# Embedding, pair products and a two-layer head on 8 cores: weight transfers of 64 rows by all columns, and a tail without GpSimd

**Trace summary.** The page is one execution under the profiler, slowest core; times in us unless marked ns, Lnnn a source line. Parts: engine busy times, 40 slices in busy tenths (PEclk is TensorE's granted clock), DMA queues, the critical chain, the costliest instruction groups (busy, mean ns, idle before and its releaser), DMA issues.

```text
span 82.7 us, 907 instructions; the slowest of 8 cores (79.8 to 82.7 us)
## 1 busy us (share of the span) xinstructions
PE 68.0 (82%) x284; PEld 45.9 (55%) x284; DVE 52.5 (64%) x100; ACT 43.8 (53%) x73; POOL 32.4 (39%) x33
## 2 busy tenths in 40 slices
PE   0599829970699999999999949969998967879990
PEld 0243115320578888888787436445968736548860
DVE  5910006537691978647975866666689999929970
ACT  3322348054835374286397299396799550568001
POOL 0087735346874377068878600000000470090000
PEclk9999999998555999999999999999999999999999
DMA  0998998979889968998999999977799855000000
GB/s 10 121 248 196 334 270 162 271 258 281 164 251 220 281 162 277 300 229 261 326 288 265 325 222 269 315 210 290 208 305 305 324 148 167 0 0 0 0 0 0
DMA packets 5898, 17.08 MB, mean 207 GB/s; under 512 B 1252, under 2 KB 1349, under 8 KB 5894
## 3 DMA queue, kind: packets, MB, share of 16 engines
q1 hardware_dynamic: 5060, 16.17, 65.5%
q0 software_dynamic: 832, 0.85, 7.3%
q10 hardware_dynamic: 2, 0.01, 0.0%
HBM read 17.02 MB, written 0.00 MB: 206 GB/s over the span
## 4 chain that ended last, share of the span: by engine, by line
DMA 51%; DVE 24%; ACT 12%; PE 5%; issue 3%; SPq 2%; ACTq 0%; DVEq 0%
DMA w_raw<-w 51%; DVE w_lo L275 14%; ACT w_hi L444 7%; DVE weighed L593 3%; ACT by_row L469 3%; DVE gram L552 3%; PE side L371 3%; DVE square L574 2%; PE sums L403 2%; SPq L303 1%; DVE tail L567 1%; ACT x_hi L455 1%; PE side L430 1%; DVE x_turned L538 1%; SPq L290 0%
## 5 line engine op out<-in xcount | busy, mean ns | idle before, releaser
L275 DVE TENSOR_TENSOR w_lo<-w_raw,w_hi 128x978 fp32r<-128x978 f32 (+3 forms) x30 | 34.8, 1182 | 24.0 <-ACT w_hi L444 24.0
L444 ACT CAST w_hi<-w_raw 128x1024 fp32r<-128x1024 f32 (+3 forms) x32 | 30.4, 979 | 8.8 <-DMA w_raw<-w 8.7
L331 POOL DMA_INDIRECT z<-emb,idx x24 | 25.3, 1052 | 15.0 <-DMA w_raw<-w 10.4
L403 PE MATMUL sums<-w_hi,x_hi 128*128 128x512 f32 (+3 forms) x60 | 21.3, 431 | 5.1 <-ACT x_hi L455 3.3
L403 PE MATMUL sums<-w_lo,x_hi 128*128 128x512 f32 (+3 forms) x60 | 20.4, 418 | 2.3 <-DVE w_lo L275 1.7
L403 PE MATMUL sums<-w_hi,x_lo 128*128 128x512 f32 (+3 forms) x60 | 19.7, 405 | 0.0
L403 PEld LDWEIGHTS sums<-w_hi,x_hi 128*128 128x128 f32 (+1 forms) x60 | 10.7, 202 | 8.9 <-ACT x_hi L455 4.2
L403 PEld LDWEIGHTS sums<-w_lo,x_hi 128*128 128x128 f32 (+1 forms) x60 | 11.2, 198 | 7.6 <-DVE w_lo L275 4.8
L275 POOL TENSOR_TENSOR w_lo<-w_raw,w_hi 128x1024 fp32r<-128x1024 f32 x2 | 4.4, 2211 | 22.9 <-ACT w_hi L444 22.9
L403 PEld LDWEIGHTS sums<-w_hi,x_lo 128*128 128x128 f32 (+1 forms) x60 | 11.9, 198 | 2.6
L424 PE MATMUL sums<-w_row,ones 1*128 1x512 f32 (+1 forms) x8 | 7.0, 1057 | 3.1 <-DVE ident L524 3.1
(11 more groups left out here) (36 smaller groups left out, 31.8 us busy)
## 6 DMA issues: line engine op xcount, KB each, us to landing
w_raw<-w SPq DMA_DIRECT2D x14, 512.0 KB, 6.5
w_raw<-w SPq DMA_DIRECT2D x14, 489.0 KB, 6.2
w_raw<-w SPq DMA_DIRECT2D x3, 192.0 KB, 3.3
by_row<-w SPq DMA_DIRECT2D x1, 512.0 KB, 5.0
by_row<-w SPq DMA_DIRECT2D x1, 489.0 KB, 8.1
z<-emb,idx POOLq DMA_INDIRECT x24, 5.9
w_raw<-w SPq DMA_DIRECT2D x1, 174.8 KB, 2.4
z_pair<-emb,idx POOLq DMA_INDIRECT x2, 6.0
```

The source lines that it names most:

```text
L275: return compute.tensor_tensor(w_lo[0:rows_of(k), split_slot(k), columns(n)], w_raw[0:rows_of(k), raw_slot(k), columns(n)], w_hi[0:rows_of ...
L331: pool.indirect_dma_start(out=z[:, g, m, :], out_offset=None, in_=emb, in_offset=bass.IndirectOffsetOnAxis(ap=idx[:, at:at + 1], axis=0), ...
L403: last = nc.tensor.matmul(sums[c][:, 0:WIDTH[c]], x[0:rows, k - 1, :], w[0:rows, split_slot(k), COL[c]:COL[c] + WIDTH[c]], start=False, st ...
L444: nc.scalar.copy(w_hi[0:rows_of(k), split_slot(k), columns(n)], w_raw[0:rows_of(k), raw_slot(k), columns(n)]).then_inc(w_hi_done, 1)
```

**Timings so far.**

| | before |
|---|---|
| median of 3 runs | 84.43 us (84.34 to 85.8) |
| profiled execution | 84.48 us |
| its span, slowest core (3) | 82.7 us, granted clock 0.959 |
| its span, fastest core (5) | 79.8 us, granted clock 1.000 |
| PE busy | 68.0 us (82%) |
| DVE busy | 52.5 us (64%) |
| ACT busy | 43.8 us (53%) |
| POOL busy | 32.4 us (39%) |
| HBM read | 17.02 MB, 206 GB/s over the span |
| chain that ended last | DMA 51%, DVE 24%, ACT 12%, PE 5% |

**Reference program.**

```python
# x_dense [1024, 13], x_sparse [1024, 26], emb [26, 6250, 64], w1 [2002, 2002]
sparse_embed = emb_tables[arange(26)[None, :], x_sparse]        # B, 26, 64
z = sparse_embed.reshape(B, 26 * 64)
gram = jnp.einsum('bik,bjk->bij', sparse_embed, sparse_embed)
inner = gram[:, iu, ju]                                         # 325 pairs, i < j
dnn_in = jnp.concatenate([x_dense, z, inner], axis=-1)          # B, 2002
h = jax.nn.relu(dnn_in @ w1 + b1)
out = jax.nn.sigmoid(h @ w2 + b2)
```

**Change tried.** A weight transfer is now 64 rows of a tile by all 2,002 columns (8,008 bytes a row) instead of 128 rows by 1,024 or 978 columns (4,096 or 3,912 bytes a row). The matrix in HBM loses its padding to 2,048 columns and its split into two column halves. Every piece now waits for both halves of its tile. The last tile comes in two transfers (64 and 32 rows) instead of four. GpSimd makes no `w_lo`; VectorE makes them all. Of the four sets of pair products ScalarE reads the last two alone, all four row groups of each, and VectorE reads only the first two. Some steps of the tail move by one piece. Lines that only drop a name are left out.

```diff
--- before.py
+++ after.py
@@ -57,16 +57,15 @@
 SETS = 4
 TENSOR_STEPS = sorted([(0, "T", 0)] + [(n, "P", g) for g, n in enumerate(PAIRS_AT)] +
                       [(22, "G", 0), (22, "G", 1), (23, "G", 2), (23, "G", 3),
-                       (25, "X", 0), (27, "X", 1), (28, "X", 2)], key=lambda step: step[0])
+                       (25, "X", 0), (28, "X", 1), (29, "X", 2)], key=lambda step: step[0])
 SCALAR_STEPS = sorted([(0, "T", 0), (17, "E", 0)] + [(n, "H", g) for g, n in enumerate(TURN_AT)] +
                       [(n, "C", g) for g, n in enumerate(COPY_AT)] +
-                      [(23, "G", 0), (24, "G", 1), (26, "G", 2), (26, "G", 3),
-                       (27, "X", 0), (28, "X", 1), (29, "X", 2)], key=lambda step: step[0])
+                      [(23, "G", 0), (24, "G", 1), (25, "G", 2), (26, "G", 3),
+                       (27, "X", 0), (29, "X", 1), (30, "X", 2)], key=lambda step: step[0])
 VECTOR_STEPS = sorted([(n, kind, g) for g, n in enumerate(TURN_AT) for kind in "DL"] +
-                      [(23, "G", 0), (24, "G", 1), (25, "G", 2), (25, "G", 3), (25, "S", 0),
-                       (26, "X", 0), (27, "S", 1), (28, "X", 1), (29, "X", 2)], key=lambda step: step[0])
-
-POOL_LOW = [26, 28]
+                      [(23, "G", 0), (24, "G", 1), (26, "S", 0), (27, "X", 0),
+                       (28, "S", 1), (28, "X", 1), (30, "X", 2)], key=lambda step: step[0])
+
 SPLIT_AT = 9
 
 
@@ -122,7 +121,7 @@
     x_sparse = nc.dram_tensor("x_sparse", [ROWS, FIELDS], I32, kind="ExternalInput").ap()
     x_dense = nc.dram_tensor("x_dense", [ROWS, DENSE], F32, kind="ExternalInput").ap()
     emb = nc.dram_tensor("emb", [FIELDS * VOCAB, K], F32, kind="ExternalInput").ap()
-    w1 = nc.dram_tensor("w1", [KT, 2, P, HALF_WIDTH], F32, kind="ExternalInput").ap()
+    w1 = nc.dram_tensor("w1", [KT, P, HID], F32, kind="ExternalInput").ap()
     w2 = nc.dram_tensor("w2", [1, HID], F32, kind="ExternalInput").ap()
     b2 = nc.dram_tensor("b2", [1, 1], F32, kind="ExternalInput").ap()
     out = nc.dram_tensor("out", [ROWS, 1], F32, kind="ExternalOutput").ap()
@@ -175,9 +174,8 @@
         w2_copied = sem("w2_copied")
         early_zero = sem("early_zero")
         b2_in = sem("b2_in")
-        w_in_first = [sem(f"w_in_first{h}") for h in range(2)]
-        w_in = [[sem(f"w_in{j}_{h}") for h in range(2)] for j in range(RAW)]
-        w_in_last = [sem(f"w_in_last{c}") for c in range(CHUNKS)]
+        w_in_first = [sem(f"w_in_first_{part}") for part in range(2)]
+        w_in = [[sem(f"w_in{j}_{part}") for part in range(2)] for j in range(RAW)]
         ident_step = sem("ident_step")
         ident_done = sem("ident_done")
         pad_zero = sem("pad_zero")
@@ -201,7 +199,6 @@
         tail_done = sem("tail_done")
         w_hi_done = sem("w_hi_done")
         w_lo_done = sem("w_lo_done")
-        w_lo_pool = sem("w_lo_pool")
         w_used = sem("w_used")
         sum_made = sem("sum_made")
         weighed_done = sem("weighed_done")
@@ -247,14 +244,16 @@
         def split_slot(k):
             return (k - 1) % SPL
 
-        def piece_loaded(engine, n):
-            k, cs = PIECES[n]
+        def half_loaded(engine, m):
+            k, part = divmod(m, 2)
             if k == 0:
-                engine.wait_ge(w_in_first[cs[0] // 2], 16)
-            elif k < KT - 1:
-                engine.wait_ge(w_in[raw_slot(k)][cs[0] // 2], 16 * ((k - 1) // RAW + 1))
+                engine.wait_ge(w_in_first[part], 16)
             else:
-                engine.wait_ge(w_in_last[cs[0]], 16)
+                engine.wait_ge(w_in[raw_slot(k)][part], 16 * ((k - 1) // RAW + 1))
+
+        def tile_loaded(engine, k):
+            half_loaded(engine, 2 * k)
+            half_loaded(engine, 2 * k + 1)
 
 
         def split_so_far(n):
@@ -264,11 +263,7 @@
             engine.wait_ge(w_hi_done, split_so_far(n))
 
         def low_made(engine, n):
-            by_pool = sum(m <= n for m in POOL_LOW)
-            if n in POOL_LOW:
-                engine.wait_ge(w_lo_pool, by_pool)
-            else:
-                engine.wait_ge(w_lo_done, split_so_far(n) - by_pool)
+            engine.wait_ge(w_lo_done, split_so_far(n))
 
         def low_w(compute, n):
             k, _ = PIECES[n]
@@ -288,26 +283,22 @@
         @block.sync
         def _(sp):
             sp.dma_start(idx[:], x_sparse).then_inc(idx_in, 16)
-            for n, (k, cs) in enumerate(PIECES):
-                if n >= IN_FLIGHT:
-                    piece_loaded(sp, n - IN_FLIGHT)
-                if n == SMALL_AT:
+            for m in range(2 * KT):
+                k, part = divmod(m, 2)
+                if m >= IN_FLIGHT:
+                    half_loaded(sp, m - IN_FLIGHT)
+                if m == SMALL_AT:
                     sp.dma_start(tail[:, 0:DENSE], x_dense).then_inc(dense_in, 16)
                     sp.dma_start(bias2[:], b2).then_inc(b2_in, 16)
                 if k > RAW:
 
-                    low_made(sp, PIECE_OF[k - RAW, cs[0]])
-                half, first = divmod(COL[cs[0]], HALF_WIDTH)
-                width = sum(WIDTH[c] for c in cs)
+                    low_made(sp, PIECE_OF[k - RAW, CHUNKS - 1])
+                rows = slice(P // 2 * part, LAST_LOADED if k == KT - 1 and part == 1 else P // 2 * (part + 1))
                 if k == 0:
-                    sp.dma_start(w_first[:, columns(n)], w1[k, half, :, first:first + width]
-                                 ).then_inc(w_in_first[cs[0] // 2], 16)
-                elif k < KT - 1:
-                    sp.dma_start(w_raw[:, raw_slot(k), columns(n)], w1[k, half, :, first:first + width]
-                                 ).then_inc(w_in[raw_slot(k)][cs[0] // 2], 16)
+                    sp.dma_start(w_first[rows, 0:HID], w1[k, rows, :]).then_inc(w_in_first[part], 16)
                 else:
-                    sp.dma_start(w_raw[0:LAST_LOADED, raw_slot(k), columns(n)],
-                                 w1[k, half, 0:LAST_LOADED, first:first + width]).then_inc(w_in_last[cs[0]], 16)
+                    sp.dma_start(w_raw[rows, raw_slot(k), 0:HID], w1[k, rows, :]
+                                 ).then_inc(w_in[raw_slot(k)][part], 16)
             sp.wait_ge(y_done, 1)
             sp.dma_start(out.rearrange("r o -> o r"), y[0:1, :]).then_inc(out_done, 16)
             sp.wait_ge(out_done, 16)
@@ -327,7 +318,7 @@
                     at = 2 + SIDES * g + m
                     if at >= FREE_GATHERS:
 
-                        piece_loaded(pool, FREE_PIECES + 3 * (at - FREE_GATHERS) // 4)
+                        half_loaded(pool, FREE_PIECES + 3 * (at - FREE_GATHERS) // 4)
                     pool.indirect_dma_start(
                         out=z[:, g, m, :], out_offset=None, in_=emb,
                         in_offset=bass.IndirectOffsetOnAxis(ap=idx[:, at:at + 1], axis=0),
@@ -336,9 +327,6 @@
 
             pool.wait_ge(first_used, 1)
             nc.gpsimd.memset(by_row[:, :, :, FIELDS:].rearrange("p t a f -> p (t a) f"), 0.0).then_inc(pad_zero, 1)
-            for n in POOL_LOW:
-                high_made(pool, n)
-                low_w(nc.gpsimd, n).then_inc(w_lo_pool, 1)
 
         @block.tensor
         def _(pe):
@@ -383,7 +371,7 @@
 
                 cs = PIECES[n][1]
                 pe.wait_ge(x_first_done, 1)
-                piece_loaded(pe, n)
+                tile_loaded(pe, 0)
                 for c in cs:
                     pe.wait_ge(w2_copied, c + 1)
                     last = nc.tensor.matmul(sums[c][:, 0:WIDTH[c]], x_first[:], w_first[:, COL[c]:COL[c] + WIDTH[c]],
@@ -440,7 +428,7 @@
                 if k > SPL:
 
                     act.wait_ge(w_used, split_so_far(PIECE_OF[k - SPL, cs[0]]))
-                piece_loaded(act, n)
+                tile_loaded(act, k)
                 nc.scalar.copy(w_hi[0:rows_of(k), split_slot(k), columns(n)],
                                w_raw[0:rows_of(k), raw_slot(k), columns(n)]
                                ).then_inc(w_hi_done, 1)
@@ -472,7 +460,7 @@
 
             def read_pairs(g):
                 act.wait_ge(gram_made, g + 1)
-                for s in (0, 1):
+                for s in (0, 1) if g < 2 else range(SIDES):
                     rows = slice(QUAD * s, QUAD * (s + 1))
                     last = nc.scalar.copy(gram_part(rows, g), set_part(rows, g, s))
                 last.then_inc(gram_act, 1)
@@ -526,7 +514,7 @@
                 last.then_inc(ident_done, 1)
 
             def split_w(n):
-                if PIECES[n][0] == 0 or n in POOL_LOW:
+                if PIECES[n][0] == 0:
                     return
                 high_made(dve, n)
                 low_w(nc.vector, n).then_inc(w_lo_done, 1)
@@ -569,7 +557,6 @@
             def turn_gram(half):
                 if half == 0:
                     dve.wait_ge(gram_act, SETS)
-                    dve.wait_ge(gram_dve, SETS)
                 fields = slice(0, SPLIT_AT) if half == 0 else slice(SPLIT_AT, FIELDS)
```

(6 more changed lines are left out.)

**Effect.** New time over old: 1.1745, so slower.

| | before | after |
|---|---|---|
| median | 85.04 us (83.88 to 87.33, 10 runs) | 99.44 us (98.33 to 99.94, 10 runs) |
| ratio after to before | | 1.1745, 95% interval 1.168 to 1.181 |
| span of the slowest core | 82.7 us (core 3) | 97.9 us (core 5) |
| PE busy | 68.0 us (82%) | 72.4 us (74%) |
| DVE, ACT busy | 52.5, 43.8 us | 52.0, 45.6 us |

The change costs 17%. The medians are over all runs; the ratio leaves out runs in which the cores of a die were slowed. In the profiled executions the slowest core has the same bytes to read and nearly the same busy time of VectorE and ScalarE, and takes 15.2 us longer. The queue lines of the page of the changed kernel answer to the earlier trace rows: packets, MB, share of 16 engines; then the issues, with us to landing.

What follows compares the result with a forecast made beforehand. Weight transfers bound it up to about 45 us, with TensorE's limit close by; 84.4 less 1.2 (start), 0.5 (weight waits) and 0.4 (tail), plus 0.3 (whole-tile wait), gives 82.6 us, between 80.0 and 87.5.

Steps and rivals of the forecast that it cites:

- the sum: Whole kernel: 84.4 - 1.2 - 0.5 + 0.3 - 0.4 = 82.6 us.
- the sixth transfer: Start of the weight stream: the sixth half tile lands about 1.2 us earlier, and TensorE starts so much earlier.
- the strongest way to a slower kernel: Weight transfers: 64 rows written at a lower rate, 67 us stream a tenth longer, 88 us; slower by over 2%: 0.32.
- longer packets speed the stream up: Weight stream: half of a fixed part near 0.09 us a packet goes away; 6 to 8% off in the likeliest case.
- 0.5 us in the middle: Between 40 and 60 us: shorter waits for weights give back 0.5 us.
- The tail: End of kernel: VectorE regains 2.4 us on subtractions, drops 1.6 us of copies; ScalarE takes 1.3 more; net 0.4 us gained.
- Waiting for a whole tile: Before a tile's first piece: costs little at the start, since six halves were wanted anyway; later may cost 0.3 us.

**Why the prediction was wrong: transfers that stay within partitions 0 to 63 or 64 to 127 run at 200 GB/s, not 255.**

- **The main cause.** A transfer that writes partitions 0 to 63 or 64 to 127 alone is served more slowly than one that reaches both halves. With the transfers cut into even and odd rows, and nothing else changed in the changed kernel, the time was 84.77 us in place of 99.44; the stretch from 10 to 60 us ran at 259 GB/s in place of 198 on the slowest core. Longer packets, HBM layout and 64 rows a transfer were the same in both. The new tail alone, on the transfers of before, took 83.81 us where the kernel before took 84.01, so nearly the whole loss lies with the partitions that a transfer writes.
- **The mechanism, as far as it is shown.** Padding the rows to 8,192 bytes left 98.79 us, cutting the packets back to 4 KB left 98.78. Moving the block to rows 32 to 95, with the outer 32 and 32 in two transfers, gave 90.92 us, and within that run the packets of the middle block took 0.34 us at the median and those of the outer blocks 0.56 (core 3). Packet for packet the price is a factor of two: a row of 8,008 bytes took 0.30 us at the median over both halves and 0.62 on one side, a part row of 4,096 bytes 0.16 and 0.31. The stream lost only 22% of its rate, since over both halves 13% of the 8,008-byte packets take more than twice the median (mean 0.42 us) and on one side under 1% do (mean 0.62); what holds those packets up isn't shown. With five in flight in place of three it was 96.64 us, and the landing took 12.7 us in place of 8.1. So the limit goes with the side of row 64 on which a transfer's rows lie, and transfers in one queue hardly overlap across the two sides. Inside the memory itself nothing was measured. The Trainium skill, "SBUF — State Buffer", section on the DMA port swizzle, states that partitions 0 to 63 reach only 8 of 16 ports and gives 218 GB/s as what 8 ports can carry. The traces agree: 190 to 217 GB/s in the 10 us windows of the changed kernel between 10 and 80 us. The same page's section "Can I just issue two DMAs to hit both halves?" says that two at once brought 6% over one. Here the next transfer in the queue was always on the other side, and the rate stayed at 198 GB/s, or 212, 7% more, with five in flight.
- **Step that failed: the sum put the cost of writing 64 neighbouring rows at nothing.** It let the stream run as fast as before or faster, with the sixth transfer landing 1.2 us earlier; it landed 3.0 us later (21.6 against 18.6 us), and TensorE's first product of split weights started 4.3 us later. The prediction did name this mechanism, as the strongest way to a slower kernel, at 88 us: the stream a tenth longer, 4 us of it reaching the end. That is a right mechanism with a wrong price, and its 88 us already lay above the range given, which ended at 87.5. The last weights landed 18.3 us later (70.3 to 88.6 us), 27% of a stream of 68 us, and 15.2 of them reached the end. Both factors were too small. The rate sank from 255 to 198 GB/s, not by a tenth. And part of a small delay may hide behind busy engines, but once the stream is the only limit, the rest counts in full: from the last landing to the end of the span there were 12.4 us before and 9.3 after, so just 3.1 us were absorbed.
- **A second step that failed: longer packets speed the stream up.** The prediction took two queues' mean packet times (0.171 us for 3.2 KB, 0.116 for 1.0 KB) and read a fixed part of 0.09 us off them, of which half the packets would be saved. The gathers differ from the weight rows in more than size, and both means hold small packets beside the large, so that line through two points meant nothing. Over both halves of the partitions, a row of weights took 0.304 us at the median as one packet, and 0.159 + 0.153 = 0.312 us as two, of 4,096 and 3,912 bytes: one packet less saves 0.008 us. The queue's engine time says no more: 857 us with 8 KB, and 867 and 901 us in two executions with the same 4 KB transfers. The forecast gain of 6 to 8% of the stream, 1.2 us at the start and 0.5 us in the middle, wasn't there even where the partitions were right.
- **The tail was judged rightly in kind.** The prediction expected VectorE's 2.69 us subtraction beside GpSimd's to go back to about 1.2 and the net to be a gain of 0.4 us. With the tail alone it took 1.18 us and TensorE's wait behind it fell from 1.39 to 0.26 us; the time, 83.81 against 84.01 us, shows no difference clear of the spread. The Trainium skill, "SBUF — State Buffer", section "Who interferes with whom", states that a VectorE instruction with two SBUF inputs contends with a GpSimd one that reads SBUF; the 2.69 us beside the GpSimd subtraction and 1.18 us without it agree.
- **Waiting for a whole tile** was put at 0.3 us. With even and odd rows that wait and the new tail are all there, and the time was 84.77 us against 83.81 with the new tail alone: about 1 us. The last packet of weights ended as early (68.0 against 68.3 us, mean of the cores), and from there to the end of the span it took 13.6 us against 12.0. The last tile comes in two transfers in place of four there, and each of its pieces waits for both, which fits; this wasn't tried by itself.
- **TensorE's clock** was not in the sum. TensorE waited 11.7 us for `x_hi` (3.3 before). The granted clock was 0.68 from 20 to 30 us, after a wait of 4.8 us, and 0.66 from 50 to 60, after one of 4.1 us, a mix of 1.2 and 2.4 GHz in both; before, the first of these dips was there (0.66) and the second was not. Busy time rose from 68.0 to 72.4 us. The chain that ended last is 85% weights and 1% TensorE, so these 4.4 us lie beside the path.

**What to carry to other kernels.**

Cut a transfer by columns, or by even and odd rows, and keep each one spread over both halves of the partitions; a block of rows 0 to 63 or 64 to 127 lost a fifth of the rate here (198 against 255 GB/s), and the next transfer in the queue doesn't make up for it by being on the other side. Before a queue that is near the bound is reshaped, price the rival by its full loss of rate: where two limits lie close together, slowing one of them reaches the end nearly in full (15.2 of 18.3 us here). A cost a packet can't be read from two queues with different work.

**What the runs showed of the hardware that was not expected.**

- Packets of 4 KB and 8 KB ran at the same rate: 98.78 and 98.79 to 99.44 us on one side of the partitions, and 0.312 against 0.304 us a row of weights at the median where both halves were reached.
- 64 rows a transfer is no handicap by itself: with even and odd rows, 2,820 packets took 64.5% of 16 engines' span, the 5,060 of the kernel before 65.5%.
- One side of the partitions doubles the time of a packet (0.30 to 0.62 us for 8,008 bytes) but costs a stream on 8 cores only 22% of its rate.
- A block of rows 32 to 95 is not slow like 0 to 63: its packets took 0.34 to 0.47 us at the median, by core, and those of the blocks of 32 outside it 0.54 to 0.56. The cores came apart over the middle block: the two that ended at 83.5 us had 0.34 and 0.36 us there, the three that ended last (88.5 to 89.1 us) 0.41 to 0.47. Why they differ isn't shown.
